# Inputs of experts 0 and 1 gathered on TensorE with one-hot matrices instead of read back from DRAM, in a macaron layer (expert FFN, attention, expert FFN)

### What is the reference?

```python
def _layernorm(x, eps=1e-05):                       # over the last axis
    m, v = mean(x), var(x)
    return (x - m) / sqrt(v + eps)

def ffn(inputs, gate_w, w1, b1, w2, b2):            # 2048 tokens of 128, E = 8 experts, DFF = 512
    tokens = inputs.reshape(-1, 128)
    capacity = ceil(1.25 * 2048 / 8)                # 320
    logits = einsum('td,ed->te', tokens, gate_w)
    probs = softmax(logits)
    mask = one_hot(argmax(probs), 8)
    ranks = cumsum(mask, axis=0) - 1.0
    keep = (ranks < capacity) * mask
    sec_mask = one_hot(ranks, capacity) * keep[:, :, None]
    dispatch = einsum('tec,td->ecd', sec_mask, tokens)
    h = relu(einsum('ecd,edh->ech', dispatch, w1) + b1)
    expert_out = einsum('ech,ehd->ecd', h, w2) + b2
    return einsum('tec,ecd->td', probs[:, :, None] * sec_mask, expert_out)

def attention(states, ...):                         # 4 batches of 512, 16 heads of 64
    q, k, v = tanh(states @ W + bias) for each of the three
    alpha = softmax(causal(q k^T / 8))
    return tanh((alpha v) @ Wo + bo)

x = x + 0.5 * ffn(_layernorm(x), ...)
x = x + attention(_layernorm(x), ...)
x = x + 0.5 * ffn(_layernorm(x), ...)
```

### Which lines change?

For experts 0 and 1 the kernel no longer waits for the slots in DRAM. The normalised tokens XN are kept as two f16 parts (NH, NL). For each tile VectorE compares the tokens' slot numbers (`spot`) with a row of the expert's 320 slot numbers (`order`), which gives a one-hot matrix of 128 tokens by 320 slots in f16 (HOT). TensorE multiplies both parts with it and sums over the tiles in PSUM, which gives the expert's input with the features on the partitions. In the first stage that is done for all 16 tiles; in the second for the last batch's four alone: slots filled by batches 0 to 2 are read back from DRAM before the end of attention, normalised, turned and kept (`part`), and added to the sum. The rows of experts 0 and 1 are still read back whole, later, since the outputs need them. The order of SyncE's loads is new, the token loads of experts 1 and 4 to 7 now stand behind the hidden matmuls of expert 1. The largest magnitude of the attention weights is found in one pass by absolute value, in four parts, and between the matrices of expert 1 and its gathered input. TensorE runs 8 and 7 `keep_busy` matmuls in place of 15 and 16.

```diff
--- before.py
+++ after.py
...
@@ -189,6 +192,11 @@
         cn = [sb(f"cn{u}", [P, GT, P], F32) for u in range(2)]
         CT = sb("CT", [P, NPAIR, GN], F32)
         yT = sb("yT", [P, GN], F32)
+        flat = lambda tile: tile.rearrange("p a n -> p (a n)").bitcast(F16)
+        NH = flat(CT[:, 0:2, :]).rearrange("p (t d) -> p t d", d=P)
+        NL = Pl[0][:].rearrange("p a n -> p (a n)")[:, 0:NT * P].rearrange("p (t d) -> p t d", d=P)
+        HOT = [flat(Pf0[:]).rearrange("p (t n) -> p t n", n=CAP), flat(CT[:, 2:7, :]).rearrange("p (t n) -> p t n", n=CAP)]
+        part = [Tq[e][:, 0:CAP] for e in range(2)]
 
         SC = ctx.enter_context(nc.psum_tensor("sc", [P, 4, 512], F32))
         sc = [SC[:, i, :] for i in range(4)]
...
@@ -264,20 +272,34 @@
                 if phase:
                     fill(1)
                     for g in range(NG):
+                        if g == NG - 1:
+                            sp.wait_ge(S["scattered"], 16 * (2 * NT - GT))
+                            load_tokens(0, 1)
+                            load_tokens(1, 1)
                         sp.wait_ge(S["x_added"], g + 1)
                         sp.dma_start(out_v[:, GT * g:GT * g + GT, :], X[:, GT * g:GT * g + GT, 0:P]).then_inc(S["rows_kept"], 16)
                 else:
                     sp.dma_start(xmid.rearrange("(p j) d -> p j d", p=P), x_rows.rearrange("(p j) d -> p j d", p=P)).then_inc(S["rows_kept"], 16)
+                def next_w1(e):
+                    sp.wait_ge(S["h_ps"], FT * (n0 + e + 1))
+                    load_w1(e + 2)
+
+                def next_w2(e):
+                    sp.wait_ge(S["y_ps"], n0 + e)
+                    load_w2(e + 1)
+
+                next_w1(0)
                 sp.wait_ge(S["scattered"], 16 * NT * (phase + 1))
-                for e in range(E):
+                for e in (2, 3, 0):
                     load_tokens(e, phase)
-                for e in range(E):
+                next_w2(1)
+                next_w1(1)
+                for e in (1, 4, 5, 6, 7):
+                    load_tokens(e, phase)
+                for e in range(2, E - 1):
                     if e + 2 < E:
-                        sp.wait_ge(S["h_ps"], FT * (n0 + e + 1))
-                        load_w1(e + 2)
-                    if 1 <= e < E - 1:
-                        sp.wait_ge(S["y_ps"], n0 + e)
-                        load_w2(e + 1)
+                        next_w1(e)
+                    next_w2(e)
                 for e in range(E - 2, E):
                     sp.wait_ge(*scattered_by(n0 + e))
                 if not phase:
...
@@ -347,6 +367,10 @@
             pool.memset(bvs[:], 0.0).then_inc(S["bvs_zero"], 1)
             for u in range(2):
                 pool.memset(Vh[u][:, :, :, HD:HD + 1], 1.0)
+            pool.iota(order[:, :, 0:MAIN].rearrange("p e (j q) -> p e j q", j=2), [[CAP, 2], [1, 2], [2, P]], base=0,
+                      channel_multiplier=0, allow_small_or_imprecise_dtypes=True)
+            pool.iota(order[:, :, MAIN:CAP], [[CAP, 2], [1, REST]], base=MAIN, channel_multiplier=0,
+                      allow_small_or_imprecise_dtypes=True).then_inc(S["order_ready"], 1)
             pool.wait_ge(S["slots_empty"], 16)
             for k, (t0, tiles) in enumerate(FIRST):
                 dispatch(k, 0, t0, tiles)
@@ -404,8 +428,10 @@
             step(NG, 0)
             batch_dispatch(NG - 2)
             batch_inv_std(NG - 1)
+            for e in range(2):
+                pool.wait_ge(xe_in[e], 32)
+            pool.wait_ge(xr_in[0], 64)
             batch_dispatch(NG - 1)
-            pool.sem_inc(S["nearly"], 1)
             experts(1)
 
 
@@ -463,12 +489,28 @@
                 act.wait_ge(S["xa_ps"], g + 1)
                 act.activation(XH[:, GN * g:GN * g + GN], tT[:], ACT.Copy).then_inc(S["x_hi"], 1)
 
+            def split_n(n, g):
+
+                act.wait_ge(S["xn_ready"], n + 1)
+                act.activation(NH[:, GT * g:GT * g + GT], XN[:, GT * g:GT * g + GT], ACT.Copy).then_inc(S["n_hi"], 1)
+
+            def keep_part():
+
+                act.wait_ge(S["part_ps"], 1)
+                act.activation(part[0], pj1[:, 0:CAP], ACT.Copy)
+                act.activation(part[1][:, MAIN:CAP], pj1[:, CAP:CAP + REST], ACT.Copy)
+                act.activation(part[1][:, 0:MAIN], sc[0][:, 0:MAIN], ACT.Copy).then_inc(S["part_ready"], 1)
+
+            split_n(0, 0)
             copy_xt(0, 0, sc[0])
             exp_logits(0, *FIRST[0])
             copy_xt(1, 1, sc[1])
+            split_n(1, 1)
             copy_xt(2, 2, sc[0])
             exp_logits(1, *FIRST[1])
             copy_xt(3, 3, sc[1])
+            split_n(2, 2)
+            split_n(3, 3)
             exp_logits(2, *FIRST[2])
             for k in range(3):
                 if k == 0:
@@ -542,8 +584,10 @@
             copy_ct(NPAIR * NG - 2, NPAIR - 2)
             copy_ct(NPAIR * NG - 1, NPAIR - 1)
             out_tanh(NG - 1, pj0)
+            split_n(2 * NG - 1, NG - 1)
             copy_xt(2 * NG - 1, 0, tT)
             exp_logits(NS - 1 + NG, 0, GT)
+            keep_part()
             experts(1)
 
 
@@ -585,10 +629,24 @@
             def experts(phase):
                 n0, loads = E * phase, E // 2 * phase
 
-                def tokens(e):
-                    pe.wait_ge(S["xm_ready"], n0 + e + 1)
+                def gather(e):
+
                     if n0 + e:
                         pe.wait_ge(S["xe_ready"], n0 + e)
+                    for g in range(NG - 1 if phase else 0, NG):
+                        done = NG + 1 if phase else g + 1
+                        pe.wait_ge(S["n_hi"], done)
+                        pe.wait_ge(S["n_lo"], done)
+                        pe.wait_ge(S["hot_ready"], 2 * NG + e + 1 if phase else NG * e + g + 1)
+                        for t in range(GT * g, GT * g + GT):
+                            first, final = t == (NT - GT if phase else 0), t == NT - 1
+                            mm(tT[:, 0:CAP], NH[:, t, :], HOT[e][:, t, :], start=first, stop=False)
+                            last = mm(tT[:, 0:CAP], NL[:, t, :], HOT[e][:, t, :], start=False, stop=final)
+                    last.then_inc(S["xe_ps"], 1)
+
+                def tokens(e):
+                    pe.wait_ge(S["xm_ready"], (E - 2) * phase + e - 1)
+                    pe.wait_ge(S["xe_ready"], n0 + e)
                     for j in range(2):
                         last = nc.tensor.transpose(tT[:, P * j:P * j + P], XM[e % 2][:, j, :], identf[:])
                     if e % 2 == 0:
@@ -625,13 +683,15 @@
                         last = nc.tensor.transpose(cx[:, P * j:P * j + P], YT[e // 2 % 2][:, o:o + P], identf[:])
                     last.then_inc(S["back_ps"], 1)
 
-                tokens(0)
+                gather(0)
                 hidden(0)
-                tokens(1)
-                for e in range(E - 2):
+                gather(1)
+                outputs(0)
+                hidden(1)
+                tokens(2)
+                for e in range(1, E - 2):
                     hidden(e + 1)
-                    if e:
-                        turn_back(e - 1)
+                    turn_back(e - 1)
                     tokens(e + 2)
                     outputs(e)
                 outputs(E - 2)
@@ -669,8 +729,8 @@
             first_logits(2, 2)
             first_logits(3, 2)
             rank_tokens(2, *FIRST[2], rbank[2])
-            pe.wait_ge(S["nearly"], 1)
-            keep_busy(15)
+            keep_busy(8)
+            pe.wait_ge(S["rank_read"], NS)
             experts(0)
 
             def norm_x(g):
@@ -864,9 +924,13 @@
             pe.wait_ge(S["x_added"], NG)
             turn_batch(NG - 1)
             route_logits(NG - 1, sc[1])
+            pe.wait_ge(S["part_in"], 1)
+            for j in range(2):
+                nc.tensor.transpose(pj1[:, P * j:P * j + P], XM[0][:, j, :], identf[:])
+                nc.tensor.transpose(sc[0][:, P * j:P * j + P], XM[1][:, j, :], identf[:])
+            nc.tensor.transpose(pj1[:, MAIN:MAIN + P], XMR[:], identf[:]).then_inc(S["part_ps"], 1)
             rank_batch(NG - 1, sc[3])
-            pe.wait_ge(S["nearly"], 2)
-            keep_busy(16)
+            keep_busy(7)
             experts(1)
 
 
...
@@ -946,15 +1010,44 @@
                 s.done(dve.tensor_tensor(sd[:, a], slot[:, a], tok[:, tiles_at], ALU.subtract))
                 s.done(dve.tensor_tensor(sk[:, a], sd[:, a], keep[:, a], ALU.mult))
                 dve.tensor_tensor(idx[:, tiles_at], sk[:, a], tok[:, tiles_at], ALU.add).then_inc(S["idx_ready"], 1)
+                if near:
+                    dve.tensor_tensor(spot[:, tiles_at], sk[:, a], tok[:, tiles_at], ALU.add).then_inc(S["spot_ready"], 1)
                 s.end()
+
+            def low_n(n, g):
+
+                dve.wait_ge(S["n_hi"], n + 1)
+                tiles = slice(GT * g, GT * g + GT)
+                dve.tensor_tensor(NL[:, tiles], XN[:, tiles], NH[:, tiles], ALU.subtract).then_inc(S["n_lo"], 1)
+
```

(95 more changed lines are left out.)

### What did one profiled run look like?

One profiled execution on the slowest core, in us unless ns is written; L12 is line 12 of the kernel. 1 busy time (PEld: TensorE's weight loads), 2 busy tenths in 40 slices (PEclk: granted clock), 3 DMA queues, 4 the chain that ended last, 5 costly groups with the idle time before them and its releaser, 6 DMA issues.

```text
span 474.5 us, 11164 instructions
## 1 busy us (share of the span) xinstructions
PE 397.1 (84%) x4555; PEld 298.3 (63%) x4555; DVE 308.8 (65%) x786; ACT 244.7 (52%) x361; POOL 204.8 (43%) x173
## 2 busy tenths in 40 slices
PE   1544899627899999999999999999999988469992
PEld 1431677404677787687878587878587854226771
DVE  5885455555899867478799379798389893323321
ACT  1100464203877787377778377777377731005541
POOL 6564044630554353145444266435266523120546
PEclk9997799956999999999999999999999999679997
DMA  7912443154000000000000000000010001034430
GB/s 214 357 47 77 117 132 113 55 146 157 1 3 1 3 1 3 1 24 3 1 3 1 8 30 14 1 3 2 7 31 13 3 2 44 8 95 125 125 107 35
DMA packets 24923, 25.10 MB, mean 53 GB/s; under 512 B 2601, under 2 KB 21104, under 8 KB 24601
## 3 DMA queue, kind: packets, MB, share of 16 engines
q1 hardware_dynamic: 20976, 17.99, 12.5%
q0 software_dynamic: 2304, 4.25, 2.6%
q10 hardware_dynamic: 1592, 2.14, 1.2%
HBM read 16.38 MB, written 9.58 MB: 55 GB/s over the span
## 4 chain that ended last, share of the span: by engine, by line
PE 60%; DVE 22%; issue 6%; POOL 5%; DMA 4%; ACT 1%; ACTq 1%; SPq 1%; DVEq 0%; POOLq 0%
PE sc L735 8%; PE sc L605 8%; PE pj L614 6%; PE pj L704 6%; DVE Pl L1117 6%; DVE Ph L1112 5%; PE tT L784 4%; PE cx L767 4%; PE cx L769 3%; PE cx L768 3%; PE pj L714 3%; PE tT L562 3%; POOL disp L328 2%; PE pj L735 2%; PE pj L784 2%
## 5 line engine op out<-in xcount | busy, mean ns | idle before, releaser
L735 PE MATMUL sc<-Tq,Tk 64*128 64x128 f32 (+2 forms) x640 | 78.6, 345 | 0.0
L767 PE MATMUL cx<-Vh,Ph 128*128 128x65 f16 x640 | 65.1, 195 | 8.1 <-DVE cn L1126 3.7
L735 PEld LDWEIGHTS sc<-Tq,Tk 64*128 64x128 f32 x640 | 62.4, 187 | 11.6
L1112 DVE CAST Ph<-Pf 128x1024 f16<-128x1024 f32 (+1 forms) x48 | 49.2, 1026 | 31.2 <-ACT Pf L509 31.0
L767 PEld LDWEIGHTS cx<-Vh,Ph 128*128 128x128 f16 x640 | 58.2, 97 | 14.0 <-DVE cn L1126 5.5
L768 PE MATMUL cx<-Vl,Ph 128*128 128x64 f16 x640 | 64.9, 193 | 0.0
L769 PE MATMUL cx<-Vh,Pl 128*128 128x65 f16 x640 | 64.6, 193 | 0.0
L768 PEld LDWEIGHTS cx<-Vl,Ph 128*128 128x128 f16 x640 | 58.7, 98 | 0.3
L769 PEld LDWEIGHTS cx<-Vh,Pl 128*128 128x128 f16 x640 | 58.7, 97 | 0.0
L436 ACT ACTIVATE hT<-sc,RT 128x320 f32<-128x320 f32 x64 | 33.7, 527 | 44.4 <-PE sc L605 43.7
L358 POOL TENSOR_TENSOR Vl<-Tv,Vh 128x512 f16<-128x512 f32 x16 | 19.1, 1197 | 68.0 <-ACT Vh L501 67.9
(11 more groups left out here) (198 smaller groups left out, 1022.1 us busy)
## 6 DMA issues: line engine op xcount, KB each, us to landing
W<-in_L_ffn_w SPq DMA_DIRECT2D x32, 256.0 KB, 2.7
disp<-empty SPq DMA_DIRECT2D x2, 1320.0 KB, 7.6
XE<-disp SPq DMA_DIRECT2D x16, 132.0 KB, 2.2
X<-xmid SPq DMA_DIRECT2D x4, 256.0 KB, 3.9
out<-X SPq DMA_DIRECT2D x4, 256.0 KB, 2.3
XR<-disp SPq DMA_DIRECT2D x16, 33.0 KB, 2.1
X<-in_L_attn_states SPq DMA_DIRECT2D x2, 256.0 KB, 3.2
X<-in_L_attn_states SPq DMA_DIRECT2D x1, 512.0 KB, 5.1
```

Source lines behind the costliest of these rows:

```text
L735: m = mm(score_bank(h, c)[:, o + x:o + y], Tk[u][half(h), q:q + P], Tq[u][half(h), q + x:q + y], start=False, stop=last and (c, h) != (2, 0))
L767: mm(cx[:, o:o + HD + 1], Ph[u][:, h, a:a + P], Vh[u][:, kt, h, :], start=kt == 0, stop=False)
L1112: dve.tensor_copy(Ph[u][:, :, at], Pf[u][:, :, at]).then_inc(S["p_hi"], 1)
```

### How long did it take before?

| | |
|---|---|
| time, median of 3 runs | 477.14 us (475.88 to 477.61) |
| the profiled execution's own time | 476.21 us |
| its span in the profile | 474.5 us |
| TensorE matmul busy | 397.1 us, 84% |
| VectorE busy | 308.8 us, 65% |
| ScalarE busy | 244.7 us, 52% |
| GpSimd busy | 204.8 us, 43% |
| mean granted TensorE clock | 0.948 |
| TensorE, VectorE, GpSimd busy, 31.0 to 48.2 us | 6.57, 11.38, 8.06 us (clock 0.83) |
| the same, 412.5 to 424.7 us | 5.82, 2.28, 3.90 us (clock 0.78) |

### What did the forecast say?

TensorE, nearly always busy from expert 2's first matmuls, was taken to bound both expert stages, with VectorE the limit ahead of them in the first; 477.1 - 7.8 - 3.1 gave about 466.2 us, range 462 to 470.5.

### Faster or slower?

New time over old: 0.9722, so faster.

The changed kernel takes 463.42 us (462.67 to 464.16, 8 runs) against 476.69 us (475.56 to 477.61, 8 runs) before: ratio 0.9722, 95% interval 0.9708 to 0.9736. Its profiled execution took 462.97 us and spans 461.2 us, 13.3 us less than the span before.

A forecast was written before the change was run, and what follows sets the result against it.

The forecast's parts named there:

- the mechanism: Both expert stages: experts 0 and 1 run during scatter and loads, moving expert 2's first matmuls forward; gains 7.8 and 3.1 us.
- The second stage was forecast at 7.8 us: Second expert stage: expert 2 starts 9.2 us earlier, less 1 for expert 4's late rows and 0.4 for a slow clock.
- The step that carried it: Second stage: loads of experts 2 and 3 replace those of 0 and 1, landing at about 423.4 us as today.
- The first stage was forecast at 3.1 us: First expert stage: expert 2 starts near 54.1 instead of 58.5 us, less 1 for slow clock and 0.3 at the start.
- one term: First stage: all-reduce needs 6.3 us again after the maximum near 46, ends near 52.4, and VectorE waits for it.
- VectorE's work: First stage: 32 compares at 0.27 us, two subtractions 1.3, a copy 0.7, one weights pass 4.4; maximum ready near 46.
- The slow clock: First stage: 1 us taken off the gain for a slow clock after TensorE's wait.
- The late rows of expert 4: Second stage: expert 4's token loads wait behind expert 1's hidden matmuls and reach VectorE late; 1 us off the gain.
- The way to a slower end: Compares and scatter issues block each other, 0.8 us per compare; first stage loses some 13 us, kernel about 482; slower 0.04.

### Why was the prediction right?

Forecast were 466.2 us and a range of 462 to 470.5; measured were 463.4. The direction and the mechanism held, and the gain was 13.3 us where 10.9 were forecast. Part of the nearness is luck: in the first stage expert 2 came 3.2 us earlier than forecast, and 2.5 us of the first stage's gain were lost again in places that the forecast did not name there.

**The main cause: TensorE does experts 0 and 1 while the tokens of the others travel through DRAM.** In the profiles the stretch from the last slot numbers to the hidden matmuls of expert 2 shrinks from 27.57 to 19.67 us in the first expert stage and from 22.04 to 13.34 in the second, 16.6 us in sum, and 3.3 us are lost elsewhere. With TensorE held back until the scatter had landed, and all else of the change kept, the kernel took 483.8 us, 20 more than with the change, and the stretch in the second stage was 21.97 us again. The filled wait also keeps the clock up: the hidden matmuls of expert 0, which came behind the wait before the change, took 4.61 and 4.08 us in the two stages then (granted clock 0.51 and 0.58), and 2.39 in both with the change. Their row of the second stage before the change:

```profile
424.70 4.08 PE sc L605 x8
```

With only the first stage changed the span fell by 5.9 us, with only the second by 7.8, so the stages add.

**The second stage was forecast at 7.8 us and gave 8.2** (8.70 to expert 2, 0.19 ahead of it, less 0.69 behind it). The step that carried it was right: the loads of experts 2 and 3 move into the place of those of 0 and 1, and a chain of nearly the same length now ends at expert 2's matmuls. Forecast for that were 12.8 us from the slot numbers, measured 13.34; in three other builds with the same second stage it was 12.50 to 12.61. The hidden matmuls of expert 0 were forecast 4.1 us behind the slot numbers and started at 411.01 us, 3.9 behind them.

**The first stage was forecast at 3.1 us and gave 5.1; here one term was wrong.** The forecast took VectorE for the limit: it let GpSimd's all-reduce over the weights' maximum take 6.3 us from the moment the maximum is ready, and VectorE wait for it before it copies expert 2's tokens. In fact the 6.3 us run from GpSimd's last scatter issue: the all-reduce ended 6.25 us behind it before the change and 6.26 us after. With a second pass over the weights the maximum came 4.5 us later, and the all-reduce started 0.14 us behind it. With the change it ended at 48.99 us instead of the forecast 52.4, and expert 2 started at 50.91 instead of 54.1. What set the pace instead was TensorE: from expert 0's hidden matmuls to the transposes of expert 2's tokens it had no pause, and VectorE had expert 1's input ready 1.2 us before TensorE took it. That the row before the change had 6.3 us between a scatter issue and the end of the all-reduce, with the maximum ready since 40.28 us, already allowed this reading.

**VectorE's work was sized well otherwise.** A compare took 0.23 us for the 0.27 assumed, and the maximum was ready at 45.97 us for the 46 forecast. By the Trainium skill, page "VectorE: DVE Perf Modes", section "What auto-detection actually checks", an operation of one source whose tensors are all 16 bits wide, with step one and in SBUF, can move more than one element per cycle. The trace fits that: at the pace of the reduction of 1024 f32 elements (1.15 us) the 320 f16 elements of a compare would take 0.36 us, and they took 0.23.

**One pass over the weights is part of the gain.** VectorE delivered expert 1's input at 46.4 us, and TensorE took it at 47.60. With the second pass put back TensorE was 3.45 us late at expert 1 and 5.4 us at expert 2, and the span was 4.2 us longer. Expert 2 then started at 56.28 us, so with two passes in that place the first stage keeps 2.2 of its 7.6 us there. Without the gather the second pass cost nothing: before the change VectorE was through with both at 40.28 us and then waited 4.84 us for the rows.

**The slow clock was priced in the wrong place.** The forecast took off 1 us for a slow clock behind a wait of TensorE in the first stage. There was no such wait: TensorE was busy for 16.46 of 17.2 us, and only its gather matmuls up to 34.1 us ran at half the later speed. The clock was lost at the start of attention, which the forecast took as unchanged: there the granted clock was 0.50 over the first ten microseconds, where the kernel before had it at 0.99 from 107.4 to 110.8 us, and attention took 298.33 us for 296.84. With 12 instead of 7 busy matmuls ahead of it attention took 295.81 us. By the Trainium skill, page "TensorE: Matmul & The Clock Gate", section "Part 1: The HAM clock gate", the array idles at 1.2 GHz and rises to 2.4 GHz only behind sustained work; the runs agree, with a clock of 0.50 behind seven busy matmuls (3.17 us) in the changed kernel and 0.98 behind twelve (5.30 us). Seven did not always leave it low: the kernel before has the same seven ahead of its 0.99. The loss is not tied to the change in the first stage: with that stage left as before, and only the second changed, attention took 298.25 us, and with a second pass over the weights added to the change 296.03. All of the difference lies in attention's first 13 to 15.5 us, and what follows took 282.85 to 283.01 us in all eight profiles.

**The late rows of expert 4 were priced at 1 us in the second stage and not at all in the first.** Measured by loading them earlier, they cost 0.44 and 0.93 us.

**The way to a slower end did not come.** It needed compares of 0.8 us beside GpSimd's scatter issues. By the Trainium skill, page "SBUF — State Buffer", section "SBUF: two separate sides", VectorE and GpSimd share a pair of ports by lock, and a fast VectorE operation can keep GpSimd from writing its descriptors. Little of that is seen here: in the first stage the compares stayed at 0.23 to 0.24 us, and the scatter issues beside compares alone took 0.96 to 0.99, for 0.95 to 0.96 without them. Two took 1.38 and 1.17 us; beside these VectorE also ran its two subtractions with f32 input (0.68 and 0.67 us).

### What carries over to other kernels?

- Where a scatter and a load through DRAM come ahead of a stage, look for the first items of the stage that can be built from what is still in SBUF. Here a one-hot matmul of 0.14 us per tile and part was enough to take 8 to 9 us off the wait, and the rest of the loads then hid behind it. The gain is the idle time filled and the clock that it keeps up; the gather itself is a cost.
- Once the wait is filled, everything that shares the engine feeding the new path matters: 4.5 us more of VectorE work became 5.4 us at the next expert.
- Before a latency is carried over from a row, ask from what it runs. A wait that starts at one event and ends at another can have begun at a third.

### What did the runs show of the hardware that was not expected?

- The all-reduce on GpSimd ended 6.03 to 6.30 us behind the end of the last scatter issue in six profiles, in which its input was there early, and 0.51 to 0.52 us behind its input in the two in which that came more than 7 us behind the issue.
- The length of attention varied between 296.0 and 298.3 us in seven profiles with seven busy matmuls ahead of it; with twelve it was 295.8. The difference lies in its first 13.0 to 15.5 us and goes with the granted clock there; behind that stretch all eight profiles agree within 0.2 us.
- After 3.48 us without work TensorE ran the next eight matmuls in 4.08 us instead of 2.15.
- Two of GpSimd's scatter issues took 1.38 and 1.17 us instead of 0.95 to 0.99; both overlapped a subtraction of 512 f32 elements on VectorE, and those that overlapped f16 compares alone took 0.99 us at most.
